# A graph kernel's softmax layers: one-hot matrix and sums 42 columns wide, eight banks of sums in the third layer

### What does this kernel compute?

```python
def _softmax_aggregate(msg, dst, n):
    m = jax.ops.segment_max(msg, dst, num_segments=n)
    ex = jnp.exp(msg - m[dst])
    denom = jax.ops.segment_sum(ex, dst, num_segments=n)
    alpha = ex / denom[dst]
    return jax.ops.segment_sum(msg * alpha, dst, num_segments=n)

def _genconv(x, src, dst, W1, b1, g, be, W2, b2):
    n = x.shape[0]
    msg = jax.nn.relu(x[src]) + EPS_MSG
    out = _softmax_aggregate(msg, dst, n) + x
    h = out @ W1 + b1
    ...
for i in range(3):
    x = _genconv(x, src, dst, W1[i], b1[i], gamma[i], beta[i], W2[i], b2[i])
    x = jax.nn.relu(x)
```

### Which lines change?

The one-hot matrix has 42 columns in place of 128, so nothing in it needs zeroing and the memset in the setup goes; the products of the softmax sums (and, in the first layer, of the attributes' sums) are 42 columns wide. In the third layer the products go round all eight banks, VectorE adds a group's sums seven groups behind its product and after that step's multiplication, and the quotient and the node's row move with it. Layers 1 and 2 keep two banks and two groups.

```diff
--- before.py
+++ after.py
@@ -116,7 +116,7 @@
         ring = sb("ring", [P, RING, J, 320])
         msg = ring[:, :, :, 0:D]
         ex = ring[:, :, :, D:2 * D]
-        onehot = sb("onehot", [P, RING, J, P])
+        onehot = sb("onehot", [P, RING, J, W])
         spare = sb("spare", [P, 4, GE])
         onehotT, relb = (spare[0:3 * W, 2 * k:2 * k + 2, :].rearrange("p b q -> p (b q)").bitcast(BF16)
                          .rearrange("p (b q) -> p b q", b=4) for k in range(2))
@@ -247,8 +247,7 @@
             for t in (*few0_e, few0_h):
                 e.memset(t[:, :], 0.0).then_inc(S("const"), 1)
             e.memset(xT_all[:, N:NP], 0.0).then_inc(S("zeros"), 1)
-            e.memset(onehot[:, :, :, :], 0.0).then_inc(S("zeros"), 1)
-            e.wait_ge(S("zeros"), 2)
+            e.wait_ge(S("zeros"), 1)
 
         def setup_pe(e, S):
             e.wait_ge(S("const"), 10)
@@ -786,6 +785,7 @@
         def edges_phase(layer):
             attr, term = layer == 0, layer == 1
             both = attr or term
+            banks, late = (2, 2) if both else (8, 7)
             ea = [work[:, s, 0:J * DE].rearrange("p (j c) -> p j c", j=J) for s in range(4)]
             eaT = [work[:, 4 + s, 0:2 * P] for s in range(2)]
             er = [ring[:, s, :, 2 * D:2 * D + HALF] for s in range(RING)]
@@ -876,7 +876,7 @@
                         wait(e, S("er"), k)
                         wait(e, S("agg0"), k - 2)
                         for j in range(J):
-                            ins = e.matmul(ps[5 + k.off % 2][0:HALF, 0:P], er[k.off % RING][:, j, :],
+                            ins = e.matmul(ps[5 + k.off % 2][0:HALF, 0:W], er[k.off % RING][:, j, :],
                                            onehot[:, k.off % RING, j, :], start=(j == 0), stop=(j == J - 1))
                         ins.then_inc(S("e0_sums"), 1)
                     if term and (i - 3).inside(NG):
@@ -887,14 +887,13 @@
                             ins = few0_of(e, ps[5 + k.off % 2], t, e0T[k.off % RING])
                         ins.then_inc(S("few_e0"), 1)
                     if i.inside(NG):
-                        s, bank = i.off % RING, ps[i.off % 2]
-
+                        s, bank = i.off % RING, ps[i.off % banks]
+
+                        wait(e, S("acc"), i - banks)
                         wait(e, S("mexp"), i)
-                        wait(e, S("onehot"), i)
-                        wait(e, S("acc"), i - 2)
                         for k, rows in enumerate((ex, msg)):
                             for j in range(J):
-                                ins = e.matmul(bank[:, k * P:(k + 1) * P], rows[:, s, j, :], onehot[:, s, j, :],
+                                ins = e.matmul(bank[:, k * W:(k + 1) * W], rows[:, s, j, :], onehot[:, s, j, :],
                                                start=(j == 0), stop=(j == J - 1))
                         ins.then_inc(S("sums"), 1)
                     if both and (i - 1).inside(NG):
@@ -922,27 +921,30 @@
                         wait(e, S("e0_sums"), i - RING)
                     make_onehot(e, i).then_inc(S("onehot"), 1)
 
+                def total(k):
+                    by = e.value_load(shifts[0:1, bass.ds(k.times(1), 1)], min_val=0, max_val=W)
+                    wait(e, S("sums"), k)
+                    wait(e, S("acc"), k - 1)
+                    new = ps[k.off % banks][:, 0:2 * W].rearrange("p (k w) -> p k w", k=2)
+                    e.tensor_tensor(sums[k.off % 4][:, :, 0:W], sums[(k.off - 1) % 4][:, :, bass.ds(by, W)], new,
+                                    ALU.add).then_inc(S("acc"), 1)
+
                 def step(i):
                     if i.base is None and i.off == 0:
                         onehot_of(i)
-                    if (i - 2).inside(NG):
-
-                        k = i - 2
-                        by = e.value_load(shifts[0:1, bass.ds(k.times(1), 1)], min_val=0, max_val=W)
-                        wait(e, S("sums"), k)
-                        wait(e, S("acc"), k - 1)
-                        new = ps[k.off % 2][:, 0:2 * P].rearrange("p (k w) -> p k w", k=2)[:, :, 0:W]
-                        e.tensor_tensor(sums[k.off % 4][:, :, 0:W], sums[(k.off - 1) % 4][:, :, bass.ds(by, W)], new,
-                                        ALU.add).then_inc(S("acc"), 1)
+                    if both and (i - 2).inside(NG):
+                        total(i - 2)
                     if i.inside(NG):
                         s = i.off % RING
                         wait(e, S("exp"), i)
                         e.scalar_tensor_tensor(out=msg[:, s, :, :], in0=msg[:, s, :, :], scalar=EPS_MSG,
                                                in1=ex[:, s, :, :], op0=ALU.add, op1=ALU.mult).then_inc(S("mexp"), 1)
+                    if not both and (i - late).inside(NG):
+                        total(i - late)
                     if i.base is not None or i.off + 1 < NG:
                         onehot_of(i - -1)
-                    if (i - 2).inside(NG):
-                        k = i - 2
+                    if (i - late).inside(NG):
+                        k = i - late
                         wait(e, S("acc"), k)
                         e.reciprocal(aggr[k.off % 4], sums[k.off % 4][:, 0, 0:W]).then_inc(S("quot"), 1)
                     if attr and (i - 2).inside(NG):
@@ -956,13 +958,13 @@
                         wait(e, S("few_e0"), k - RING)
                         e.tensor_scalar(e0T[k.off % RING], ps[4][:, 0:2 * P].rearrange("p (j c) -> p j c", j=J), 0.0,
                                         None, ALU.max).then_inc(S("e0T"), 1)
-                    if (i - 2).inside(NG):
-                        k = i - 2
+                    if (i - late).inside(NG):
+                        k = i - late
                         t = aggr[k.off % 4]
                         wait(e, S("quot"), k, 2, 1)
                         e.tensor_tensor(t, t, sums[k.off % 4][:, 1, 0:W], ALU.mult).then_inc(S("quot"), 1)
-                    if (i - 4).inside(NG):
-                        k = i - 4
+                    if (i - late - 2).inside(NG):
+                        k = i - late - 2
                         w = window_start(e, k)
                         if attr:
                             wait(e, S("e0_sums"), k)
@@ -975,7 +977,7 @@
                         wait(e, S("node"), k - 1)
                         e.tensor_tensor(acc[:, 0, bass.ds(w, W)], aggr[k.off % 4], xT_all[:, bass.ds(w, W)],
                                         ALU.add).then_inc(S("node"), 1)
-                pipeline(e, NG, RING, 2 * RING, 4, step)
+                pipeline(e, NG, RING, 2 * RING, late + 2, step)
 
             names = ["params", "kept", "quot", "node", "issued", "eaT", "er", "exp", "ea_turned", "e0", "agg0", "e0_sums", "mexp", "acc", "sums", "zero",
                      "onehot", "idx"] + ["e0T", "few_e0", "term"] + [f"{n}{s}" for n in ("ea", "term_out") for s in range(4)]
```

### What did one profiled run look like?

The page is one execution under the profiler, slowest core; times in us unless marked ns, Lnnn a source line. Parts: engine busy times, 40 slices in busy tenths (PEclk is TensorE's granted clock), DMA queues, the critical chain, the costliest instruction groups (busy, mean ns, idle before and its releaser), DMA issues.

```text
span 4986.2 us, 97903 instructions
## 1 busy us (share of the span) xinstructions
PE 3517.0 (71%) x24267; PEld 2917.8 (59%) x24267; DVE 2375.5 (48%) x6912; ACT 1651.1 (33%) x3918; POOL 3389.0 (68%) x3446
## 2 busy tenths in 40 slices
PE   2777777777677777777655555555665999999997
PEld 1666666666555555555554555555644777777774
DVE  4344444445443333333533333333543767776775
ACT  2222222223332322222511111111433555555554
POOL 0777777774677777777377777777325777777771
PEclk9999999999999999999878888888877999999998
DMA  2222222221344444444211111111124666666662
GB/s 68 80 77 76 76 78 77 77 77 44 106 125 123 122 123 124 122 121 121 70 52 51 51 52 51 51 51 51 48 82 133 162 161 158 160 160 158 160 160 73
DMA packets 389322, 487.58 MB, mean 98 GB/s; under 512 B 131848, under 2 KB 282106, under 8 KB 389224
## 3 DMA queue, kind: packets, MB, share of 16 engines
q0 software_dynamic: 119808, 245.58, 19.2%
q1 hardware_dynamic: 263161, 237.73, 16.3%
q10 hardware_dynamic: 6255, 3.20, 0.2%
HBM read 402.97 MB, written 83.21 MB: 98 GB/s over the span
## 4 chain that ended last, share of the span: by engine, by line
POOL 49%; issue 18%; PE 13%; DMA 11%; ACT 3%; DVE 3%; SPq 2%; POOLq 1%; DVEq 0%; ACTq 0%; PEldq 0%
POOL ring L758 49%; DMA ring<-msg_table,idx_ring 5%; PE ps L897 5%; DMA ring<-h_table,idx_ring 3%; ACT ring L848 1%; DVE ring L940 1%; PE ps L1352 1%; PE ps L1371 1%; PE ps L1113 1%; PE ps L1383 1%; PE ps L1354 1%; PE ps L1389 1%; DMA xT<-in_x 1%; POOLq L77 1%; ACT acc L1082 1%
## 5 line engine op out<-in xcount | busy, mean ns | idle before, releaser
L758 POOL DMA_INDIRECT ring<-msg_table,idx_ring x2496 | 2483.0, 995 | 895.6 <-issue 740.4
L897 PE MATMUL ps<-onehot,ring 128*128 128x128 f32 x9984 | 1471.8, 308 | 903.8 <-DVE ring L940 902.8
L897 PEld LDWEIGHTS ps<-onehot,ring 128*128 128x128 f32 x9984 | 1345.8, 217 | 1081.4 <-DVE ring L940 1034.2
L848 ACT ACTIVATE ring<-ring,negc 128x512 f32<-128x512 f32 x624 | 450.1, 721 | 2518.1 <-DMA ring<-msg_table,idx_ring 2518.1
L758 POOL DMA_INDIRECT ring<-h_table,idx_ring x832 | 829.6, 997 | 271.1 <-issue 236.4
L940 DVE SCALAR_TENSOR_TENSOR ring<-ring 128x512 f32<-128x512 f32 x624 | 432.7, 694 | 1043.9 <-ACT ring L848 1043.9
L935 DVE TENSOR_TENSOR work<-work,ps 128x84 f32<-128x84 f32 x624 | 151.8, 243 | 487.5 <-PE ps L897 350.0
L1352 PE MATMUL ps<-ident,ring 128*128 128x128 f32 x1664 | 258.0, 278 | 142.8 <-DMA ring<-h_table,idx_ring 139.1
L872 PE MATMUL ps<-ident,work 128*128 128x128 f32 x832 | 170.8, 287 | 202.4 <-DMA work<-in_edge_attr 202.4
L1352 PEld LDWEIGHTS ps<-ident,ring 128*128 128x128 f32 x1664 | 186.3, 142 | 159.0 <-issue 99.9
L781 DVE TENSOR_TENSOR onehot<-rel,iota_w 128x168 f32<-128x168 f32 (+1 forms) x832 | 274.8, 330 | 6.5
(11 more groups left out here) (189 smaller groups left out, 4606.2 us busy)
## 6 DMA issues: line engine op xcount, KB each, us to landing
e_few<-spare SPq DMA_DIRECT2D x208, 256.0 KB
xT<-e_few SPq DMA_DIRECT2D x208, 256.0 KB
work<-in_edge_attr SPq DMA_DIRECT2D x414, 128.0 KB
ring<-msg_table,idx_ring POOLq DMA_INDIRECT x2496, 2.5
spare<-rel_rows SPq DMA_DIRECT2D x208, 126.0 KB
ring<-h_table,idx_ring POOLq DMA_INDIRECT x832
window<-h_parts SPq DMA_DIRECT2D x624, 15.8 KB
h_parts<-ring SPq DMA_DIRECT2D x75, 93.8 KB
```

What stands on the lines that cost most here:

```text
L758: e.indirect_dma_start(out=dst[:, s, j, :], out_offset=None, in_=table, in_offset=bass.IndirectOffsetOnAxis(ap=idx_ring[:, s, j:j + 1], ax ...
L848: e.activation(ex[:, i.off % RING, :, :], msg[:, i.off % RING, :, :], ACT.Exp, bias=negc[:, :]).then_inc(S("exp"), 1)
L897: ins = e.matmul(bank[:, k * P:(k + 1) * P], rows[:, s, j, :], onehot[:, s, j, :], start=(j == 0), stop=(j == J - 1))
```

### How fast was the old version?

| | |
|---|---|
| median of 3 runs (lowest to highest) | 4994.15 us (4989.26 to 5004.54) |
| the profiled execution: its own time, its span | 4987.94 us, 4986.2 us |
| mean granted TensorE clock | 0.932 |
| TensorE matmul busy (PE) | 3517.0 us, 71% |
| VectorE busy (DVE) | 2375.5 us, 48% |
| ScalarE busy (ACT) | 1651.1 us, 33% |
| GpSimd busy (POOL) | 3389.0 us, 68% |

### Did it help?

Change in run time: +3.8%.

The changed kernel takes 5184.28 us (median of 8 runs, 5179.67 to 5190.94) beside 4993.37 us for the kernel before in the same rounds: a ratio of 1.0385, with a 95% interval of 1.0374 to 1.0396, so about 191 us slower. The profiled execution took 5186.79 us, its span is 5185.0 us.

What follows compares the result with a forecast made beforehand. The prediction took GpSimd's gathers to bound the softmax layers. To 4994 us it added 12 us, some 13 for the third layer's longer end less perhaps 1 at the ends of layers 1 and 2: 5006, shaded to 5005 us, range 4986 to 5018.

Steps and rivals of the forecast that it cites:

- GpSimd sets the pace of the softmax layers: Softmax layers: GpSimd's gathers, 977 ns each, about 5.1 us per group of four, set the pace, not TensorE.
- cut TensorE's busy time in all three layers: Softmax layers: narrower products reduce TensorE's busy time, but this is not on the path, so no gain was counted.
- The slack that the prediction counted on: Third layer: TensorE idles 403.7 us of 900, waiting for VectorE's product.
- The end of the third layer: After the last gather VectorE finishes seven open groups instead of two: about 20.7 us against 7.8, adding some 13 us once.
- The memset in the setup gives nothing: Setup: GpSimd is busy under a tenth in its first slice, so removing the memset gains nothing.
- The ends of layers 1 and 2 return about 1 us: Ends of layers 1 and 2: the last product, a little shorter, returns perhaps 1 us in all.
- The other side: All 2496 gathers: less neighbouring traffic could save 15 ns each, 37 us, ending near 4969 us; faster by over 0.3%: 0.14.
- the forecast by sign: Whole kernel: slower by about 0.2%; chance of slower by over 0.3% 0.34, within 0.3% 0.52.

### Why was the prediction wrong?

The prediction said 5005 us, within 4986 to 5018; the changed kernel took 5184.28 us. The main cause, shown by adding work and taking the width back: with products of 42 columns TensorE runs the whole first layer at the low level of its clock. A group then takes it 6.01 us, more than the 5.13 us at which GpSimd's four gathers had set the pace, and 208 groups make 183 us of it; the layer grew by 181.2 us.

**GpSimd sets the pace of the softmax layers.** True of the kernel before, and still true of the second and third layers after the change, where no gather waits longer than 0.3 us for a product. The step that failed is the one built on it: that narrower products "cut TensorE's busy time in all three layers" and so are not on the path. TensorE's busy time was taken as work that shrinks with the columns, at the rate of the kernel before. The columns gave little: with the clock high, the 16 products of a group took 1.98 us at 42 columns and 2.05 us at 128, little more than the weight loads beside them, 1.86 us for either. Only the attributes' sums, whose weight loads are 64 columns wide, got shorter, from 1.09 to 0.66 us a group. And the clock did not stay high, which outweighed that: the weight load, not changed at all, went from 191 to 331 ns, and TensorE's busy time rose from 3517.0 to 4391.9 us. With the width alone put into the kernel before, it took 5174.48 us, and with the width alone taken back out of the changed kernel 5017.51 us, beside 5002.29 us for the kernel before in the same rounds. With one unread product of 512 columns added per group to the changed kernel the clock was high most of the time and the kernel took 5012.13 us.

The slack that the prediction counted on was there in the profile, but only at one level, and it was read where it is largest: in the third layer TensorE idled 403.7 of 900 us, in the first only 216.5 of 800 us. There it waited about 1.4 us of each group of 5.13 us at the high level; the 3.7 us that are left, 1.7 times as long, are about 6.3 us by estimate and do not fit. That the level can go down was to be seen before as well: the third layer, with fewer products per group, had a granted clock of 0.83. Two neighbouring groups of it in the kernel before, 16 products each:

```profile
3002.98 3.65 PE L897 MATMUL ps<-onehot,ring 128*128 128x128 f32 x16 [3.16 <-DVE ring L940]
3008.20 2.05 PE L897 MATMUL ps<-onehot,ring 128*128 128x128 f32 x16 [1.56 <-DVE ring L940]
```

**The end of the third layer.** The mechanism and its size held. The prediction counted 20.7 us from VectorE's last large multiplication to the last node row, and 13 us more than before; measured were 20.4 us, and 12.6 us more. With the eight banks and the lag of seven alone, at the width of before, that end took 20.4 us too, and the kernel 15.2 us more than the kernel before by the medians, 6.5 to 18.5 us by the interval of the ratio.

**The memset in the setup gives nothing.** It held: the first gather starts at 127.2 us, before at 126.5.

**The ends of layers 1 and 2 return about 1 us.** At the end of the first layer it is the other way: the last products there, at the low level, take 3.64 us a group, before 2.05. The end of the second layer was not told apart.

**The other side.** The strongest way out was put on the faster side, by shorter gathers. They stayed at 976 ns in the first layer. A lower clock of TensorE, which is a way to slower, was not considered: that the kernel came out slower at all agrees with the forecast by sign, but of the 191 us only the longer end of the third layer, about 13 us, was what it had counted.

**Why the first layer and not the others.** The second layer also fell from a granted clock of 0.97 or 0.98 to about 0.7, and the third from 0.83 to 0.50, with no loss in their rate: at the low level the third needs 3.6 us of a group, and the second, which changes levels, stayed about as long as before (1195.3 us with the node phase ahead of it, 1198.2 before). In the first layer the products of a group add up to 6.01 us at the low level, more than GpSimd's four gathers take. Why the second layer keeps rising to the high level and the first does not is not shown.

On the clock, the Trainium skill, "TensorE: Matmul & The Clock Gate", Part 1, says that the default state is the slow one, that activity releases it, and that the level follows how busy the engine has lately been. The two levels agree with this case: 419 ns against 284 ns as the median of the same narrow product in the first and in the second layer. That being busy releases it does not agree: in the first layer of the kernel after, TensorE shows 800 us busy out of 800, and stays slow. What in the mix of products counts is not settled by these runs, and the two kinds of products that became narrower were never narrowed apart; they show that the narrow mix of the first layer neither raised the level nor held it, and that one wider product per group raised it, again each time that it had fallen, for a granted clock of 0.88.

The same page, under "Back-to-back issue gap", says that the spacing of products is set by the weight load and the product together. The trace agrees: 1.98 us against 2.05 us for a third of the columns, beside weight loads of 1.86 us.

### What carries over to other kernels?

An engine that waits for a quarter of its time, as TensorE did in the first layer here, has that slack only at the clock of the trace; before work is taken off TensorE, work out its time per step with every duration at the low level, and see whether it still fits under what sets the pace. Narrowing the streamed side of a product saved little here where a fresh weight load of 128 columns goes with each (2.05 to 1.98 us), and more where the weights have 64 columns (1.09 to 0.66 us), so read the two rows of weight loads and products side by side. And when a lag is lengthened, count its drain, the groups still open when the last one has come in: each of the five further groups cost VectorE 2.4 us at the end of the layer here, for nothing gained.

### What did the runs show of the hardware that was not expected?

TensorE can be busy without a gap in the records for over 1.2 ms and stay at its low level: the first layer of the changed kernel ran 16 products in 3.64 us throughout, and the kernel with one unread product of 512 columns added per group ran them in 1.98 us most of the time. Raised by eight groups with that product, the level was lost again some 10 us after the last of them, behind a wait of 2.36 us.

The granted clock of a trace is not to be trusted ahead of the first change of level in it. It had 1.00 for the first layer of the changed kernel, where the products had a median of 419 ns, and 0.50 for products as long in the run that raised the level first. The means over the span, 0.805 and 0.690 for runs of the same time, differ for the same reason. A row whose shape is the same in both kernels (a weight load of 128x128, 191 ns or about 331 ns) tells the level without the column.
